# Weighing gathered rows two by two with one VectorE instruction in a sparse four-layer GNN

## What was changed

`weighed` takes n slots (1 or 2) and multiplies them in one instruction with the weights broadcast over each head's columns. In layer 1 the two rows of a couple are weighed at once if both slots are filled to the same depth, and their sum follows as before. In layer 2 slots 0 and 1, 2 and 3 and so on are weighed at once under the same condition, and the semaphore that TensorE waits for rises by two. Each such instruction is one step of the loop over `weigh`.

```diff
-            def weighed(k):
-                m = filled(ORDERS[l][s], k)
-                both = row(k, m).rearrange("p a (h o) -> p a h o", o=D // NH)
-                p = u[0:m, k, :].rearrange("p (a h) -> p a h", a=2).unsqueeze(3).broadcast_to([m, 2, NH // 2, D // NH])
+            def weighed(k, n, m):
+                both = GB[0:m, BASE[l, s] + k:BASE[l, s] + k + n, :].rearrange("p n (a o) -> p n a o", a=2)[:, :, :, 0:HALF]
+                both = both.rearrange("p n a (h o) -> p n a h o", o=D // NH)
+                w = u[0:m, k:k + n, :].rearrange("p n (a h) -> p n a h", a=2).unsqueeze(4).broadcast_to([m, n, 2, NH // 2, D // NH])
                 e.wait_ge(S["normalized"], j + 1)
-                return e.tensor_tensor(both, both, p, ALU.mult)
-
-            for k, size in units(l, ORDERS[l][s]):
+                return e.tensor_tensor(both, both, w, ALU.mult)
+
+            t = ORDERS[l][s]
+            if l == 2:
+                for k in range(0, SLOTS[t], 2):
+                    c = 2 if k + 1 < SLOTS[t] and filled(t, k) == filled(t, k + 1) else 1
+                    weighed(k, c, filled(t, k)).then_inc(S["weighed"], c)
+                    yield
+                    if c == 1 and k + 1 < SLOTS[t]:
+                        weighed(k + 1, 1, filled(t, k + 1)).then_inc(S["weighed"], 1)
+                        yield
+                return
+            for k, size in units(l, t):
+                m = filled(t, k + size - 1)
                 if size == 1:
-                    weighed(k).then_inc(S["weighed"], 1)
+                    weighed(k, 1, m).then_inc(S["weighed"], 1)
+                    yield
+                    continue
+                if filled(t, k) == m:
+                    pair(weighed(k, 2, m))
                     yield
                 else:
-                    pair(weighed(k))
+                    pair(weighed(k, 1, filled(t, k)))
                     yield
-                    pair(weighed(k + 1))
+                    pair(weighed(k + 1, 1, m))
                     yield
-                    pair.wait()
-                    m = filled(ORDERS[l][s], k + 1)
-                    e.tensor_tensor(row(k, m), row(k, m), row(k + 1, m), ALU.add).then_inc(S["weighed"], 1)
-                    yield
+                pair.wait()
+                e.tensor_tensor(row(k, m), row(k, m), row(k + 1, m), ALU.add).then_inc(S["weighed"], 1)
+                yield
```

## The program it belongs to

```python
h = jnp.maximum(_layernorm(x, axis=-1), 0.0)
Wh = jnp.einsum('nf,hfo->hno', h, W)
f_src = jnp.einsum('hno,ho->hn', Wh, a[:, :F_out])
f_dst = jnp.einsum('hno,ho->hn', Wh, a[:, F_out:])
e = leaky_relu(f_src[:, :, None] + f_dst[:, None, :], 0.2)
attn = softmax(where(adj > 0, e, NEG_INF), axis=-1)
h_prime = jnp.einsum('hnm,hmo->hno', attn, Wh)      # layer 2: elu of it
x = x + h_prime
```

## The kernel as it stood

| | |
|---|---|
| Median of three runs | 1068.9 us (1065.57 to 1070.73) |
| Profiled execution: time, span | 1068.53 us, 1066.7 us |
| Busy: PE, DVE, ACT, POOL | 846.2, 766.1, 431.5, 607.0 us |
| First and last start of the weighing instructions (L1571) | 473.0 and 845.2 us |
| Weighing instructions (L1571) | 226, 149.4 us, mean 687 ns |
| Sums of couples (L1584), 128 rows | 30, 20.6 us, mean 688 ns |

### One profiled run, no edit

The page is one execution under the profiler, slowest core; times in us unless marked ns, Lnnn a source line. Parts: engine busy times, 40 slices in busy tenths (PEclk is TensorE's granted clock), DMA queues, the critical chain, the costliest instruction groups (busy, mean ns, idle before and its releaser), DMA issues. The chain is left out here.

```text
span 1066.7 us, 11261 instructions
## 1 busy us (share of the span) xinstructions
PE 846.2 (79%) x2766; PEld 469.4 (44%) x2766; DVE 766.1 (72%) x2357; ACT 431.5 (40%) x1280; POOL 607.0 (57%) x621
## 2 busy tenths in 40 slices
PE   0889969999954977969999999678899937485775
PEld 0344434433313866736666556244454423132332
DVE  3899996871538988927789994578889713865574
ACT  2686868311112644525444325355554431010110
POOL 6002601385777777437777710677776037777774
PEclk9989989999986999989999989778899958697998
DMA  9998998957888988747887621588877046666763
GB/s 357 411 394 335 368 423 275 307 156 215 236 278 260 299 276 283 235 160 225 239 236 212 198 72 51 153 238 238 236 203 207 31 96 185 177 197 200 205 182 127
DMA packets 84142, 244.70 MB, mean 229 GB/s; under 512 B 18310, under 2 KB 21798, under 8 KB 79977
## 3 DMA queue, kind: packets, MB, share of 16 engines
q0 software_dynamic: 43440, 144.40, 46.5%
q1 hardware_dynamic: 33116, 85.89, 21.8%
q10 hardware_dynamic: 7516, 13.63, 3.6%
HBM read 197.03 MB, written 53.66 MB: 235 GB/s over the span
## 5 line engine op out<-in xcount | busy, mean ns | idle before, releaser
L1184 POOL DMA_INDIRECT arena<-T,arena x452 | 467.9, 1035 | 268.3 <-DMA T<-arena 123.7
L808 PE MATMUL psum<-arena,misc 128*128 128x512 f32 (+3 forms) x388 | 209.1, 661 | 25.8 <-DVE arena L1571 20.8
L781 PE MATMUL psum<-arena 128*128 128x264 f32 (+1 forms) x832 | 207.2, 394 | 2.2 <-ACT arena L903 2.2
L781 PEld LDWEIGHTS psum<-arena 128*128 128x128 f32 (+1 forms) x832 | 157.5, 194 | 62.6 <-issue 25.1
L702 PE MATMUL psum<-misc,arena 128*128 128x128 f32 (+1 forms) x520 | 88.3, 296 | 118.4 <-ACT arena L887 66.6
L1571 DVE TENSOR_TENSOR arena<-arena 128x512 f32<-128x512 f32 (+3 forms) x226 | 149.4, 687 | 1.3 <-issue 0.2
L702 PEld LDWEIGHTS psum<-misc,arena 128*128 128x128 f32 (+1 forms) x520 | 65.2, 151 | 164.7 <-ACT arena L887 83.4
L856 PE MATMUL psum<-arena 128*128 128x512 f32 (+1 forms) x208 | 107.3, 663 | 19.2 <-ACT arena L900 19.2
L887 ACT ACTIVATE arena<-arena 128x512 f32<-128x512 f32 x104 | 84.9, 818 | 86.9 <-DVE arena L1441 42.3
L808 PEld LDWEIGHTS psum<-arena,misc 128*128 128x128 f32 (+3 forms) x388 | 75.4, 211 | 97.5 <-issue 68.8
L1350 DVE FIND_INDEX8 arena<-arena 128x8 uint32<-128x674 f16 x130 | 108.8, 854 | 0.0
(11 more groups left out here) (145 smaller groups left out, 1007.8 us busy)
## 6 DMA issues: line engine op xcount, KB each, us to landing
arena<-in_adj SPq DMA_DIRECT2D x25, 1663.5 KB, 11.5
T<-arena SPq DMA_DIRECT2D x75, 260.0 KB, 3.7
arena<-T,arena POOLq DMA_INDIRECT x452, 4.0
T<-arena ACTq DMA_DIRECT2D x25, 256.0 KB, 9.7
XV<-in_x SPq DMA_DIRECT2D x1, 6400.0 KB, 29.0
XV<-arena ACTq DMA_DIRECT2D x25, 256.0 KB, 3.9
PW<-arena POOLq DMA_DIRECT2D x5, 1024.0 KB, 27.0
arena<-in_x SPq DMA_DIRECT2D x1, 3072.0 KB, 18.5
```

The costliest lines, as they stand in the source:

```text
L781: last = e.matmul(p_wh_of(l, s)[0:n, a, :], ht[:, k, 0:n], WL[l][:, k, a, :], start=k == 0, stop=k == 3)
L808: e.matmul(p_num[s % 3].rearrange("p (a o) -> p a o", a=2), ident[0:m, :], halves(GB[0:m, BASE[l, s] + of[n][0], :])[:, :, 0:HALF], start= ...
L1184: e.indirect_dma_start(GB[0:n, BASE[l, s] + k, 0:ROW], None, dr["T"][l], bass.IndirectOffsetOnAxis(ap=(IDP if l else IDX)[0:n, t, k:k + 1] ...
```

## Timing with the edit

Run time stayed within half a per cent, up by 0.43%.

The changed kernel took 1075.1 us (median of 11 runs, 1069.9 to 1078.8), the kernel before 1069.5 us in the same rounds: 1.0043 times the time before (95% interval 1.0023 to 1.0063; the two medians alone stand at 1.0052). It is slower by 0.4%, not faster by 0.7%.

The account below looks back on a forecast made before the run. The prediction took VectorE as full in each layer's second half and TensorE in the middle of layer 1. Gains of 4.5 + 5 - 2 = 7.5 us of 1068.9 gave 1061.5 us, between 1053.5 and 1069.

Parts of the forecast that it names:

- the first: Layers 1 and 2, 470 to 856 us: gathers no longer set the pace; VectorE waits for one four times, 23.1 us.
- The rows: Weighing in layers 1 and 2: 77 of 226 instructions go, 0.09 us each, 7 us; 4.5 us in full stretches.
- The 0.21 us "that lone durations suggest": Weighing in layers 1 and 2: a saving per instruction gone that the prediction rejected in favour of about 0.09 us.
- The order: Layers 1 and 2: the norm's chain, issued after more rows, hides VectorE's waits for squares; 5 of 27.4 us gained.
- The 2 us that the forecast took off for norm steps back to back: Layers 1 and 2: more norm steps follow each other after the rows, bare of the overlap, about 2 us lost.
- The strongest way to the other side: Later norm chain stalls ScalarE and TensorE 0.3 us in each of 52 rounds, 16 us: 1076 us; slower at 0.09.
- the stretch that the prediction called full for VectorE: Second half of layer 2, 800 to 830 us: VectorE busy for 29.03 of 30 us.

## Review

### Why the prediction was wrong

- **The main cause.** The kernel is 0.4 to 0.5% slower because a weighing instruction of 1024 columns with both operands in SBUF holds GpSimd's gathers up until it ends. A gather that starts just after one begins lasts up to 2.00 us and not 0.95 us, and ends 0.82 us after the instruction. In layer 1 the 113 gathers sum to 123.3 us where they took 116.7 us; the last one that tiles 2 and 3 need, near the layer's end, comes 5.3 us later, VectorE waits 4.27 us for it, and the layer is 3.0 us longer. With the same order but two instructions of 512 columns each time, the ratio to before was 1.0002 (0.9981 to 1.0023); with the long instructions reading their weights from PSUM it was 0.9965 (0.9943 to 0.9987).

- **The step that failed** was the first: that gathers no longer set the pace of the two layers, since VectorE waited for one only four times. On it the change was counted on VectorE alone, and what longer instructions do to the gathers was put at nothing. A wait that is absent says that the gathers were in time, not by how much. Near the end of layer 1 of the kernel before VectorE came to tiles 2 and 3 at 620.07 us, and the last gather it needed, started at 616.55 us and 2.9 us on its way, had landed at 619.45 us: 0.6 us of slack. GpSimd had little room to make good a delay: in layer 1 it issued a gather every 1.25 us, 0.95 us of work and 0.30 us between, where none was held, and waited only once, 1.96 us for a free buffer at 598.8 us. In the changed kernel the gathers took 6.6 us more. The wait for the buffer took up 1.7 us of it and the slack 0.6 us; what was left is VectorE's wait of 4.27 us. A gain of VectorE ahead of that point could have been worth at most these 2.3 us (an estimate from the same rows), and there was none: VectorE came to tiles 2 and 3 153.9 us after the layer's first gather, before and after alike.

- **What the prediction did not look for.** The trace of before already showed the coupling: gathers of 0.95 us and others of up to 1.48 us in the same queue. One that started while VectorE weighed a row, in layer 1 of the kernel before:

```profile
541.15 0.69 DVE L1571 TENSOR_TENSOR arena<-arena 128x512 f32<-128x512 f32 x1
541.19 1.47 POOL L1184 DMA_INDIRECT arena<-T,arena  x1 [0.30 <-issue]
```

- **The rows.** The prediction counted 77 instructions that go, and they went. It put the saving of each at 0.09 us. Measured it is less: two long ones in a row take 2.36 us, and the same four rows as short instructions in the same order took 2.49 or 2.50 us in most rounds, 0.07 us for each that goes; where the sum of a couple follows, weighing starts 1.26 us before it and not 1.32 us, 0.06 us. The forecast read its pitch of 0.62 us from a run of nine that holds rows of fewer nodes, three of which took 0.73 us; three full rows in the same layer took 1.88 us, a pitch of 0.60 us. (The 0.21 us "that lone durations suggest" is the length of the instruction of 56 columns; the prediction's own figures give 0.68 - 0.53 = 0.15 us. The sum does not use it.) So the term was of about the right size as time of VectorE, but the kernel gained none of it that can be measured.

- **The order.** The prediction expected VectorE to wait less for the squares and put 5 us of that into the sum. The wait fell by 5.4 us in the trace (27.4 to 22.0 us; by 4.3 us in a second trace). It did not reach the end: with short instructions in the new order it fell by 6.4 us and the time did not move. A wait that goes is a gain only where nothing else ends last. The 2 us that the forecast took off for norm steps back to back are shown by no run on their own.

- **The strongest way to the other side**, a later norm chain that stalls the pipeline, was the wrong one: the new order with short instructions is not slower, and the long instructions in the order of before are slower still, at 1.0098 (1.0068 to 1.0128). That its 1076 us lies near the measured 1075.1 us is chance.

- **Where.** With the long instructions in layer 1 only the ratio was 1.0034 (1.0014 to 1.0054), that is 3.6 us, and layer 1 was 3.7 us longer in its trace. With them in layer 2 only it was 0.9997 (0.9974 to 1.0019): gathers are held there too, but VectorE waits for none after the layer's start. So nothing is lost there, but the gain that was forecast does not show there either, and why is open. In the stretch that the prediction called full for VectorE, 29.03 of 30 us at 800 to 830 us, TensorE was busy for 29.74 us.

- **What stays open.** The two traced executions of the changed kernel (1069.9 and 1070.9 us) are among its quickest; its ratios to before stand for 4.6 and 5.7 us. The traces show the 3 us of layer 1. The 2 us or so beyond it, and the further loss of the long instructions in the old order, lie in executions that no trace shows.

The Trainium skill, page "SBUF — State Buffer", section "SBUF: two separate sides", states the rule: a VectorE instruction "with two SBUF inputs (only against a GpSimd op that reads SBUF)" takes the shared port pair for its whole length, and the other engine blocks. The traces agree: held gathers end 0.82 us after the instruction, and with one operand in PSUM none is held by it.

### What to carry to other kernels

Before making VectorE's instructions longer, look at what GpSimd does at that time: where it gathered back to back, one long instruction with two SBUF operands held a gather longer than two short ones one after the other (gathers of up to 2.00 us against 1.49 us), and an operand moved to PSUM took the hold away. An engine that nobody waits for is not thereby free: compare when its last result lands with when it is used, and take that difference, and the time that it waits for others itself, as the most that the others can gain. Waiting time that disappears is worth nothing until the layer's end moves with it.

### What the runs showed of the hardware

- The hold goes by who comes first, to within some hundredths of a microsecond. A gather that started 0.04 us ahead of a long instruction in the changed kernel (530.73 us) took its 0.95 us, and one that started 0.02 us behind (588.05 us) still took only 0.87 us; one that started 0.05 us behind (551.72 us) took 2.00 us.
- The other way round hardly anything is held: of the 74 weighing instructions of 1024 columns and 128 rows in the changed kernel, the 46 that started while a gather was running took 1.22 to 1.26 us, the other 28 took 1.22 to 1.28 us.
- The operand's place decides, not the length: in layer 1 of the kernel with weights in PSUM none of the 42 gathers that started during a weighing instruction took over 0.97 us, while those that were held up by the addition of two SBUF rows still ended 0.82 to 0.83 us after it.
- Reading one operand from PSUM cost VectorE nothing: its weighing instructions of 1024 columns took 1219 ns on average, 1224 ns with both operands in SBUF.
